# Attention scores from two fp32r parts in 32-row tiles, their rows built on the chip, and a single fp32 down projection

## Chip, cores and metric

The kernel runs on all 8 cores of one Trainium2 chip. Each core takes 2 of the 16 sequences; nothing is exchanged between cores. The time is the device time of the slowest core in microseconds. Engines are named TensorE (PE; PEld is its weight load), VectorE (DVE), ScalarE (ACT), GpSimd (POOL) and SyncE (SP).

## What is computed

`x` is [16, 512, 128] fp32. One layer: causal attention with 16 heads of 8 channels and rotary positions, residual and layer norm, then a mixture of 16 experts of width 64 plus a shared one of width 128, residual and layer norm.

```
qkv = x @ Wqkv + bqkv                      # [B, 512, 384]
q, k = rope(q), rope(k)                    # even/odd channel pairs
w = softmax(causal(q k^T / sqrt(8)))       # 16 heads, 512 x 512
x1 = layernorm(x + (w v) @ Wproj + bproj)
s = softmax(x1 @ gate_w.T)                 # 16 experts in 4 groups
c = s on the top 4 experts within the top 2 groups, 0 elsewhere
y = sum_e c_e * ((silu(x1 @ w1_e) * (x1 @ w3_e)) @ w2_e)
out = layernorm(x1 + y + (silu(x1 @ ws1) * (x1 @ ws3)) @ ws2)
```

The results have to stay close to fp32, since the choice of experts depends on them. Therefore products that matter are made from parts: a value is rounded to fp32r (`high`) and what is left is kept as a second part (`low`), and `product` (L886 to L890) adds high x high, high x low and low x high.

## The kernel before, in words

**Opening.** x (two batches of 512 tokens) arrives by DMA and is turned on TensorE. VectorE spreads the q and k weights into four column blocks (q, q with its pairs turned, k, k turned). `project` makes the four products for one batch, VectorE adds the bias and multiplies by the cosine or sine table (`rope`), and the two halves are added (`split_add`). The sum is split into three bf16 parts (`round_part` on ScalarE, `split_rest` and `split_last` on GpSimd for q and on VectorE for the first batch's k).

**Rows of scores.** The 16 heads are taken as 4 groups of 4, and with two batches there are NG = 8 groups j. A score product contracts over 72 rows: for 8 channels, each of the three parts of q against each of the three of k. To lay out these rows, every part is written to DRAM (`bounce_part`) and read back several times (`load_group`, `load_keys`) into `qs` and `ks`, 128 partitions by 4 heads by 512 tokens.

**Two passes.** The first pass (`score_first`, `reduce_first`) computes for every query tile the scores [128 queries, 128 to 512 keys] into a PSUM bank, and VectorE adds the mask and takes the row maximum (L1194). A group has 11 such units. The maxima are split into three bf16 parts (`split_max`, GpSimd), turned into rows on TensorE (item `m`), copied by ScalarE and written by a DMA on ScalarE's queue into the last three rows of `qs`; `ks` has -1 there. So the second pass (`score_second`) gives keys by queries with the maximum already taken off; ScalarE applies the exponential to [128, 1024] tiles, GpSimd zeroes the part above the diagonal, and `weigh` multiplies by v (with a column of ones for the sum) in fp32, four heads in four 32-column strips.

**Order.** Every engine walks the same hand-written schedule: slots (j, u) with u = 0..4, five second-pass units per group. `FIRST_ENDS` says how many first-pass units are issued up to each slot, two groups ahead; `ITEM_AT_SLOT` puts transposes, projections and maxima (all in the bank psM) into slots. From (7, 4) on the feed-forward part runs in chunks n of 128 hidden values (`hidden`, 18 chunks): silu on ScalarE, `gated` on VectorE, `weighted` by the expert's share c, which is spread over partitions through DRAM (`bounce_c`), a split into two parts (`high_hidden`, `low_hidden`), and three fp32r products in `down`. `WEIGHT_AT`, `HIGH_AT`, `DOWN_AT` give the chunk at which each is done, `WEIGHT_ON_VECTOR` and `LOW_ON_VECTOR` the engine. `WARM` is the number of products on zeroes that TensorE makes at four places of the opening while it would wait.

Of the kernel before, what the change touches and what calls it, by code (L numbers as in the profile page):

```python
# [28 lines left out]
BF16 = mybir.dt.bfloat16  # L29
# [12 lines left out]
SPLIT = 3  # L42
KROWS = SPLIT * SPLIT * D
MROW = P - SPLIT
# [13 lines left out]
BF16_MINUS_ONES = float(np.uint32(0xBF80BF80).view(np.float32))  # L58
# [4 lines left out]
A_UNITS = 11  # L63
UNITS = 5
FIRST_ENDS = [
    2, 4, 5, 6, 9,
    11, 13, 16, 18, 20,
    22, 25, 27, 29, 32,
    35, 37, 39, 40, 42,
    44, 46, 49, 52, 55,  # L70
    58, 59, 61, 63, 66,
    69, 70, 72, 74, 76,
    79, 82, 86, 88, 88,
    88, 88, 88, 88, 88,
    88, 88, 88, 88, 88,
# [6 lines left out]
C_END = C_LESS + NGRP * NGRP  # L82


def constants():
# [5 lines left out]
    channel_d = (np.arange(P) // HG) % D  # L91
    c[:, C_COS:C_COS + T] = np.cos(freqs)[channel_d // 2]
    c[:, C_SIN:C_SIN + T] = np.sin(freqs)[channel_d // 2]
    c[:, C_LESS - P:C_LESS] = np.triu(np.full((P, P), MASKED, np.float32), 1)
    c[:, C_LESS:C_END] = np.tril(np.ones((NGRP, NGRP), np.float32), -1).reshape(1, -1)
# [3 lines left out]
class Chain:  # L99
# [17 lines left out]
    (-1, 2): ("m", 0),  # L117
    (0, 1): ("m", 1),
    (1, 1): ("m", 2),
# [5 lines left out]
    (4, 1): ("m", 5),  # L125
# [5 lines left out]
    (6, 1): ("m", 7),  # L131
# [19 lines left out]
FIRST_HIDDEN_AT = (7, 4)  # L151

# [14 lines left out]
HIGH_AT = {0: [0], 4: [1], 5: [2], 6: [3], 8: [4], 9: [5], 10: [6], 11: [7], 12: [8, 9], 15: [10, 11], 16: [12, 13], 17: [14, 15], 18: [16, 17]}  # L167
DOWN_AT = {6: [0, 1, 2], 8: [3], 10: [4], 12: [5, 6, 7], 13: [8], 15: [9], 16: [10, 11], 17: [12, 13], 18: [14, 15, 16, 17]}
LAST_STEP = max(*DOWN_AT, *HIGH_AT, *WEIGHT_AT)

# [3 lines left out]
LOW_ON_VECTOR = (7, 8, 10, 11, 14, 16, 17)  # L174
# [7 lines left out]
def low_before(m):  # L182

    return sum((k in LOW_ON_VECTOR) == (m in LOW_ON_VECTOR) for k in range(m))

WARM = (6, 2, 1, 26)
# [4 lines left out]
WEIGHT_LOADS = 8  # L193
S_BUFS, SH_BUFS, A_BUFS, PART_BUFS = 3, 2, 6, 4
# [39 lines left out]
EARLY_UNITS = 16  # L234
FIRST_BANK = [n % 6 if n < EARLY_UNITS else n % 2 for n in range(A_UNITS * NG)]


def first_units(j, u):
# [5 lines left out]
def bank_read(n):  # L244

    return max((k + 1 for k in range(n) if FIRST_BANK[k] == FIRST_BANK[n]), default=0)


def layer_kernel(nc, x, wqkv, bqkv, wproj, bproj, gate_w, w1, w2, w3, ws1, ws2, ws3, consts, out):
    with ExitStack() as ctx:  # L250
# [3 lines left out]
        def sem(name):  # L254
# [4 lines left out]
        identb = sb("identb", [P, P], BF16)  # L259
        mask = sb("mask", [P, T])  # L260
        bcol = sb("bcol", [P, 4])
# [3 lines left out]
        gwrow = sb("gwrow", [NEXP, E])  # L265
        gwt = sb("gwt", [P, NEXP])
        less = sb("less", [P, C_END - C_LESS])
# [3 lines left out]
        assert 3 * NC1 * P <= (S_BUFS + SH_BUFS + A_BUFS) * T  # L271
        raw = [scratch[:, n * NC1 * P:(n + 1) * NC1 * P] for n in range(3)]
# [3 lines left out]
        high = [sb(f"w{n}h", [P, NC1 * P], F32R) for n in (1, 3, 2)]  # L276
        low = [sb(f"w{n}l", [P, NC1 * P], F32R) for n in (1, 3, 2)]
        (w1h, w3h, w2h), (w1l, w3l, w2l) = high, low
# [3 lines left out]
        qs = sb("qs", [P, G, HG * T], BF16)  # L282
        ks = sb("ks", [P, G, HG * T], BF16)

        sh = first_sh + [rows[:, g, half * 2 * T:half * 2 * T + 2 * T].bitcast(F32)
                         for rows in (qs, ks) for g in range(G) for half in range(HG // 2)]
        assert len(sh) == NCHUNKS
        v = [sb(f"v{b}", [P, TT, H, VCOLS]) for b in range(B)]
        mx = sb("mx", [P, G, HG, TT])
        mparts = sb("mparts", [P, SPLIT, HG * TT], BF16)  # L290
        mrest = sb("mrest", [P, HG * TT])
        mrows = sb("mrows", [SPLIT * HG * TT, P], BF16)
# [4 lines left out]
        noughts = probs[:, 0, 0, 0:T // 2].bitcast(BF16)  # L297
# [24 lines left out]
        with ExitStack() as ctx_early:  # L322
            def early(name, shape, dt=F32):
                return ctx_early.enter_context(nc.sbuf_tensor(name, shape, dt))

            x_in = [early(f"x_in{b}", [P, TT, E]) for b in range(B)]
            brow = early("brow", [2, E])
            brope = early("brope", [2, 2, P])
            cos = early("cos", [P, T])
            sin = early("sin", [P, T])  # L330
            wraw = early("wraw", [P, 3 * E])
            wrope = early("wrope", [P, 4, P])
            wropeh = early("wropeh", [P, 4, P], F32R)
            wropel = early("wropel", [P, 4, P], F32R)
# [6 lines left out]
            rest = early("rest", [P, 2, T])  # L341
            parts = early("parts", [P, 2, SPLIT, T], BF16)

# [7 lines left out]
        ah = [sb(f"ah{n}", [P, T], F32R) for n in range(PART_BUFS)]  # L351
        al = [sb(f"al{n}", [P, T], F32R) for n in range(PART_BUFS)]
        yt = sb("yt", [P, T])
        res = [sb(f"res{b}", [P, TT, E]) for b in range(B)]


        bounce_q = nc.dram_tensor("bounce_q", [B, G, SPLIT, D, HG * T], BF16, kind="Internal").ap()
        bounce_c = nc.dram_tensor("bounce_c", [B, NEXP, T], F32, kind="Internal").ap()
        bounce_k = nc.dram_tensor("bounce_k", [B, G, D, SPLIT, HG * T], BF16, kind="Internal").ap()

# [5 lines left out]
        psM = ctx.enter_context(nc.psum_tensor("psM", [P, T], F32))  # L366

        OPENING_BANK = {"q": psA[0][:, :], "qr": psA[1][:, :], "k": psB[0][:, 0:T], "kr": psB[0][:, T:2 * T],
                        "v": psB[1][:, 0:T]}
        OPENING_ORDER = list(OPENING_BANK)  # L370
        psBias = psB[1][:, T:2 * T]
        XT_BANK = [psM, psO]
# [118 lines left out]
        def split_rest(engine, ops, b, side):  # L491
            engine.wait_ge(part_ready[side][0], b + 1)
            if b:
                engine.wait_ge(part_ready[side][2], b)
# [931 lines left out]
```

## Time and profile before

| | us |
|---|---|
| three runs | 195.9 median, 193.98 to 196.33 |
| profiled execution, its own time | 193.88 |
| its span, slowest core (5) | 191.9; the cores lie between 188.1 and 191.9 |
| TensorE busy | 149.4 (78%) |
| VectorE busy | 138.4 (72%) |
| ScalarE busy | 88.4 (46%) |
| GpSimd busy | 96.2 (50%) |
| moved by DMA | 14.91 MB |

Busy times are those of the slowest core, within one execution. Matmuls are pipelined, so a busy TensorE is not one at its peak. The granted clock of TensorE is given as a share of 2.4 GHz. Views name lines of the kernel: L1194 is the reduction of scores, L1002 the first and L1024 the second score product, L1043 the product with v, L838 the exponential, L888 to L890 the three products of `product`.

### The profile page before, as it was taken

What the parts mean: (1) busy time and instruction counts of PE and PEld (TensorE: products, weight loads), DVE (VectorE), ACT (ScalarE), POOL (GpSimd) and SP (SyncE); (2) the same over time, 40 slices, a digit from 0 to 9 for tenths busy, and PEclk for the clock granted to TensorE, in tenths of its full rate; (3) what the DMA queues carried; (4) which work ended last, traced back from release to release, by engine and by line L of the source; (5) the groups of instructions that cost most, each with busy time, mean ns of one, the idle gap of its engine ahead of it and who ended that gap; (6) DMA issues with size and microseconds to landing.
All of it is one profiled execution on the core that took longest, in us unless ns stands there. A gap on an engine that the chain in (4) does not pass through costs nothing.

```text
span 191.9 us, 2822 instructions; the slowest of 8 cores (188.1 to 191.9 us)
## 1 busy us (share of the span) xinstructions
PE 149.4 (78%) x864; PEld 83.1 (43%) x864; DVE 138.4 (72%) x476; ACT 88.4 (46%) x129; POOL 96.2 (50%) x164
## 2 busy tenths in 40 slices
PE   7199940943789998989999999699659859975930
PEld 3078510310333433333345345288448548842610
DVE  4768940898599899898999817349946972855863
ACT  2133101210465977575745888555237614334231
POOL 8805701663065599844532674145715932516830
PEclk9859995585599999999999999999978969998585
DMA  4830337767904051414000000058400005960003
GB/s 103 202 53 20 121 78 190 175 203 190 227 12 123 4 128 13 113 21 108 3 3 4 0 6 0 7 152 185 103 0 0 2 6 131 173 141 0 0 0 109
DMA packets 14963, 14.91 MB, mean 78 GB/s; under 512 B 5682, under 2 KB 11332, under 8 KB 14948
## 3 DMA queue, kind: packets, MB, share of 16 engines
q1 hardware_dynamic: 14108, 13.46, 29.6%
q10 hardware_dynamic: 840, 1.28, 3.0%
q8 instruction: 7, 0.11, 0.3%
q14 instruction: 8, 0.07, 0.1%
HBM read 12.47 MB, written 2.16 MB: 76 GB/s over the span
## 4 chain that ended last, share of the span: by engine, by line
PE 34%; DVE 30%; DMA 17%; issue 6%; ACT 4%; POOL 4%; SPq 3%; ACTq 1%; DVEq 0%; POOLq 0%
DVE psA L1194 9%; PE psB L1024 7%; PE psA L1002 6%; PE psO L1043 6%; DMA probs<-bounce_c 5%; DMA ks<-bounce_k 3%; DMA qs<-mrows 3%; PE psM L894 2%; DMA bounce_k<-parts 2%; DMA wraw<-in_L_attn_Wqkv 2%; POOL al L549 2%; DVE psB L1194 2%; PE psM L899 2%; DVE mx L1194 2%; SPq L634 1%
## 5 line engine op out<-in xcount | busy, mean ns | idle before, releaser
L1194 DVE CUSTOM_DVE_ANT_0 psA<-psA,mask 128x384 f32<-128x384 f32 (+3 forms) x113 | 53.2, 520 | 14.8 <-PE psA L1002 14.1
L838 ACT ACTIVATE probs<-psB 128x1024 f32<-128x1024 f32 x40 | 40.6, 1028 | 23.5 <-PE psB L1024 23.3
L1002 PE MATMUL psA<-ks,qs 125*128 125x384 bf16 (+3 forms) x113 | 30.1, 330 | 11.5 <-DMA ks<-bounce_k 7.2
L665 POOL TENSOR_SCALAR_AFFINE_SELECT probs<-probs 128x256 f32<-128x256 f32 (+2 forms) x72 | 26.0, 383 | 23.2 <-ACT probs L838 23.0
L1024 PE MATMUL psB<-qs,ks 128*128 128x512 bf16 (+3 forms) x128 | 24.9, 308 | 2.6 <-DMA qs<-mrows 2.6
L1002 PEld LDWEIGHTS psA<-ks,qs 125*128 125x128 bf16 x113 | 9.5, 101 | 32.8 <-DVE mx L1194 18.2
L1043 PE MATMUL psO<-probs,v 128*9 128x512 f32 (+3 forms) x256 | 22.7, 435 | 0.0
L549 POOL TENSOR_TENSOR al<-scratch,ah 128x512 fp32r<-128x512 f32 x10 | 13.3, 1338 | 10.7 <-ACT ah L867 10.6
L1194 DVE DVE_READ_ACCUMULATOR2_ANT mx<- 128x1 f32 x128 | 18.3, 143 | 0.0
L1024 PEld LDWEIGHTS psB<-qs,ks 128*128 128x128 bf16 x128 | 11.3, 100 | 11.1 <-DMA qs<-mrows 3.2
L867 ACT CAST ah<-scratch 128x512 fp32r<-128x512 f32 x17 | 10.5, 619 | 10.8 <-POOL scratch L559 5.7
L888 PE MATMUL psO<-ah,w2h 128*128 128x512 f32 x18 | 8.9, 494 | 3.7 <-POOL al L549 3.3
L739 ACT CAST parts<-roped 128x512 bf16<-128x512 f32 x4 | 2.5, 618 | 19.2 <-issue 11.6
L857 ACT ACTIVATE scratch<-psB 128x512 f32<-128x512 f32 x12 | 7.2, 598 | 6.0 <-PE psB L890 5.8
L495 POOL TENSOR_TENSOR rest<-roped,parts 128x512 f32<-128x512 f32 x3 | 3.5, 1159 | 10.9 <-ACT parts L739 10.9
L559 POOL TENSOR_TENSOR scratch<-qs,probs 128x512 f32<-128x512 f32 x6 | 7.7, 1285 | 1.3 <-DMA probs<-bounce_c 1.3
L890 PE MATMUL psO<-ah,w2l 128*128 128x512 f32 x18 | 8.1, 447 | 0.0
L889 PE MATMUL psO<-al,w2h 128*128 128x512 f32 x18 | 8.0, 446 | 0.0
L559 POOL TENSOR_TENSOR scratch<-ks,probs 128x512 f32<-128x512 f32 x3 | 3.8, 1283 | 7.8 <-DMA probs<-bounce_c 7.8
L1043 PEld LDWEIGHTS psO<-probs,v 128*9 128x9 f32 x256 | 4.1, 88 | 7.3 <-issue 7.1
L888 PEld LDWEIGHTS psO<-ah,w2h 128*128 128x128 f32 x18 | 3.9, 218 | 7.5 <-POOL al L549 5.0
L677 POOL CAST mparts<-mx 128x16 bf16<-128x16 f32 x8 | 1.6, 197 | 11.0 <-DVE mx L1194 10.9
(191 smaller groups left out, 318.0 us busy)
## 6 DMA issues: line engine op xcount, KB each, us to landing
probs<-bounce_c SPq DMA_DIRECT2D x4, 640.0 KB, 9.3
qs<-bounce_q SPq DMA_DIRECT2D x8, 288.0 KB
scratch<-in_L_ffn_w SPq DMA_DIRECT2D x3, 512.0 KB, 6.6
ks<-bounce_k ACTq DMA_DIRECT2D x12, 96.0 KB
ks<-bounce_k SPq DMA_DIRECT2D x12, 96.0 KB
probs<-bounce_c SPq DMA_DIRECT2D x4, 256.0 KB, 4.6
bounce_q<-parts SPq DMA_DIRECT2D x6, 128.0 KB
bounce_k<-parts SPq DMA_DIRECT2D x6, 128.0 KB, 3.6
```

The source lines that it names most:

```text
L549: ops.tensor_tensor(al[m % PART_BUFS][:, :], hidden_values(m), ah[m % PART_BUFS][:, :].bitcast(F32), ALU.subtract).then_inc(al_ready[m in ...
L559: ops.tensor_tensor(a[m % A_BUFS], sh[m], chosen[b][:, ch, :], ALU.mult).then_inc(a_ready[m in WEIGHT_ON_VECTOR], 1)
L665: return nc.gpsimd.affine_select(out=ap, in_=ap, compare_op=ALU.is_ge, fill=0.0, base=0, pattern=[[0, heads], [1, P]], channel_multiplier=-1)
L838: nc.scalar.activation(probs[:, j % 2, u, :], psB[(UNITS * j + u) % 2][:, :], ACT.Exp, scale=SCALE).then_inc(exp_done, 1)
L867: nc.scalar.copy(ah[m % PART_BUFS][:, :], hidden_values(m)).then_inc(ah_ready, 1)
L888: nc.tensor.matmul(dst, weights_h, right_h, start=start, stop=False)
L889: nc.tensor.matmul(dst, weights_h, right_l, start=False, stop=False)
L890: return nc.tensor.matmul(dst, weights_l, right_h, start=False, stop=stop)
L1002: last = nc.tensor.matmul(bank[:, width * i:width * i + width], qs[0:MROW, g, T * h + P * qt:T * h + P * qt + P], ks[0:MROW, g, T * h:T * ...
L1024: last = nc.tensor.matmul(psB[n % 2][:, col:col + T - P * kt], ks[:, g, at + P * kt:at + P * kt + P], qs[:, g, at + P * kt:at + T], start= ...
L1043: last = nc.tensor.matmul(psO[32 * h:32 * h + VCOLS, P * kt:T], v[j // G][:, kt, HG * (j % G) + h, :], probs[:, j % 2, unit, at:at + T - P ...
L1194: last = nc.vector.tensor_tensor_reduce(out=scores_at, in0=scores_at, in1=mask[:, T - width:T], scale=1.0, scalar=MASKED, op0=ALU.add, op1 ...
```

## The change

It replaces four things, and refits the schedule tables to them.

1. *Inputs laid out by the host.* x also comes turned, the q/k weights come as four column blocks with four bias columns, the gate turned, the expert weights in the layout in which they are used. The loads are shared between SP's and ScalarE's queues.
2. *Scores.* q and k are each two fp32r parts. A row tile of 32 partitions holds one head: three combinations of 8 channels and two rows for the maximum, 26 rows. The rows are built by selector products (a 0/1 matrix times the high and the low part) and copied out of PSUM by ScalarE, which adds -1 in the maximum rows of k. Nothing of it goes through DRAM. A first-pass fill is (query tile 3), (tiles 2 and 0) or (tile 1) of one head: 12 fills a group in two PSUM banks. The second pass takes the heads in pairs from different row tiles. The maxima have two parts, and their rows are written by two DMAs on SP's queue.
3. *Down projection.* One fp32 product per chunk; the split of the hidden values is gone.
4. *Warm-up.* `noughts` is fp32 with 512 columns; `WARM` is ten products ahead of the opening.

```diff
-SPLIT = 3
-KROWS = SPLIT * SPLIT * D
+COMBOS = 3
+KROWS = COMBOS * D
+MPARTS = 2
-A_UNITS = 11
+FILLS = 3 * HG
 FIRST_ENDS = [
-    2, 4, 5, 6, 9,
-    11, 13, 16, 18, 20,
+    3, 6, 8, 10, 12,
+    13, 15, 16, 18, 19,
...
-    (-1, 2): ("m", 0),
+    (-1, 1): ("m", 0),
-    (6, 1): ("m", 7),
+    (6, 3): ("m", 7),
...
+ROWS_AT = {(-2, 0): [2, 3], (-2, 1): [4, 5], (-2, 2): [6, 7], (-2, 3): [8, 9, 10, 11], (-2, 4): [12, 13, 14, 15]}
-DOWN_AT = {6: [0, 1, 2], 8: [3], 10: [4], 12: [5, 6, 7], 13: [8], 15: [9], 16: [10, 11], 17: [12, 13], 18: [14, 15, 16, 17]}
+DOWN_AT = {4: [0], 5: [1], 6: [2], 7: [3], 8: [4], 9: [5], 10: [6], 11: [7], 12: [8], 15: [9], 16: [10, 11], 17: [12, 13],
+           18: [14, 15, 16, 17]}
-LOW_ON_VECTOR = (7, 8, 10, 11, 14, 16, 17)
-WARM = (6, 2, 1, 26)
+WARM = (10, 1)
-        noughts = probs[:, 0, 0, 0:T // 2].bitcast(BF16)
+        noughts = probs[:, 1, 0, 0:T]
...
+            def load_mrows(j):
+                sp.wait_ge(item_free, item_no("m", j))
+                for part in range(MPARTS):
+                    sp.dma_start(qs[j // G][KROWS + part:P:32, j % G, :].bitcast(F32),
+                                 mrows[HG * TT * part:HG * TT * (part + 1), :]).then_inc(mrows_loaded, 16)
...
+            def copy_rows(n):
+                act.wait_ge(rows_turned, n + 1)
+                bank = ROW_BANK[b][n % 2]
+                if side:
+                    nc.scalar.activation(ks[b][:, g, :], bank, ACT.Identity, bias=kbias).then_inc(rows_ready, 1)
+                else:
+                    nc.scalar.copy(qs[b][:, g, :], bank).then_inc(rows_ready, 1)
...
+            high_qk(0, 0)
+            high_qk(0, 1)
+            for n in range(2 * G):
+                copy_rows(n)
+                if n == 3:
+                    high_qk(1, 0)
+            high_qk(1, 1)
+            for n in range(2 * G, 4 * G):
+                copy_rows(n)
+            for n in range(2):
+                high_weights(n)
             copy_mrows(0)
...
+            def turn_rows(n):
+                pe.wait_ge(low_ready[side], b + 1)
+                if at >= 2:
+                    pe.wait_ge(rows_ready, n - 1)
+                rows, bank = slice(32 * g, 32 * g + 32), ROW_BANK[b][n % 2]
+                nc.tensor.matmul(bank, sel[rows, 2 * side, :], qk_high[rows, b, side, :], start=True, stop=False)
+                nc.tensor.matmul(bank, sel[rows, 2 * side + 1, :], qk_low[rows, b, side, :],
+                                 start=False, stop=True).then_inc(rows_turned, 1)
             pe.wait_ge(noughts_ready, 1)
+            keep_warm(psB[1][:, 0:T], WARM[0])
...
+            def score_first(n):
+                if n >= 2:
+                    pe.wait_ge(a_reduced, n - 1)
+                rows = slice(32 * h, 32 * h + KROWS)
+                for qt in ((3,), (2, 0), (1,))[kind]:
+                    width = P * (qt + 1)
+                    last = nc.tensor.matmul(psA[n % 2][:, at:at + width], qs[j // G][rows, j % G, P * qt:P * qt + P],
+                                            ks[j // G][rows, j % G, 0:width], start=True, stop=True)
...
+                def score(h, kt, col):
+                    rows = slice(32 * h, 32 * h + BROWS)
+                    return nc.tensor.matmul(psB[n % 2][:, col:col + T - P * kt], ks[j // G][rows, j % G, P * kt:P * kt + P],
+                                            qs[j // G][rows, j % G, P * kt:T], start=True, stop=True)
+                if u < 2:
+                    score(2 * u, 0, 0)
+                    last = score(2 * u + 1, 0, T)
...
+                    score(0, 2, 0)
+                    score(2, 2, T).then_inc(kt2_first, 1)
+                    pe.wait_ge(kt2_first, j + 1)
+                    score(1, 2, 256)
+                    last = score(3, 2, T + 256)
...
-                product(psO[:, :], w2h[:, at], w2l[:, at], ah[m % PART_BUFS][:, :], al[m % PART_BUFS][:, :],
-                        start=first, stop=last).then_inc(y_added, 1)
+                nc.tensor.matmul(psO[:, :], w2s[:, at], hidden_values(m), start=first, stop=last).then_inc(y_added, 1)
```

`SIDE_AT_SLOT`, `SIDE_AT_CHUNK`, `WEIGHT_AT` and `WEIGHT_ON_VECTOR` stay. The keys and queries of both batches now have buffers of their own.

## Rows read from the trace of the kernel before

**Rows 1.** Chain of waits by time, opening: start us, us, what.

```profile
1.82 4.34 DMA wraw<-in_L_attn_Wqkv
...
11.51 0.43 PE psA L889
...
15.32 0.24 PE psB L889
...
15.83 0.76 DVE rope_sin L1154
...
18.29 0.63 ACT parts L739
...
21.47 4.49 DMA bounce_k<-parts
...
27.11 6.33 DMA ks<-bounce_k
...
34.12 0.70 DVE psA L1194
...
41.23 0.19 DVE psB L1194
...
43.34 5.46 DMA qs<-mrows
```

**Rows 2.** Windows: length; PE, PEld, DVE, ACT, POOL busy (instructions); clock, DMA share, GB/s.

```profile
33.45:48.85 15.40, 8.96 (x28) 2.82 (x28) 12.97 (x52) 2.11 (x4) 8.33 (x11) 0.61 0.78 191
48.85:104.20 55.35, 52.03 (x388) 21.91 (x389) 49.64 (x211) 36.27 (x44) 31.03 (x80) 0.97 0.26 62
104.20:123.50 19.30, 18.01 (x165) 8.51 (x168) 11.23 (x61) 14.52 (x19) 9.25 (x24) 1.00 0.01 3
123.50:157.30 33.80, 26.16 (x131) 20.60 (x120) 25.19 (x67) 17.25 (x29) 18.98 (x15) 0.92 0.27 63
157.30:172.10 14.80, 14.28 (x60) 10.80 (x58) 8.02 (x22) 5.67 (x10) 3.88 (x3) 0.96 0.70 146
172.10:183.20 11.10, 7.90 (x18) 4.69 (x18) 6.71 (x8) 3.59 (x6) 8.55 (x13) 0.69 0.00 0
```

**Rows 3.** The page's costliest groups: busy us, mean ns | idle before.

```profile
L1194 DVE CUSTOM_DVE_ANT_0 psA<-psA,mask 128x384 f32<-128x384 f32 (+3 forms) x113 | 53.2, 520 | 14.8 <-PE psA L1002 14.1
```

**Rows 4.** Chain of waits by time, the last transfer.

```profile
162.31 9.73 DMA probs<-bounce_c
```

**Rows 5.** Timeline of TensorE, opening: start us, us, what.

```profile
1.24 2.74 PE L946 MATMUL psA<-probs 128*128 128x512 bf16 x6 [1.24 <-DVE probs L1115]
...
15.63 1.05 PE L899 MATMUL psB<-wraw,xt 128*128 128x128 f32 x8
```

**Rows 6.** Groups by line and shape: busy us, mean ns | idle before.

```profile
L1024 PEld LDWEIGHTS psB<-qs,ks 128*128 128x128 bf16 x128 | 11.3, 100 | 11.1 <-DMA qs<-mrows 3.2 <-issue 2.1 <-ACT probs L838 0.9
...
L1043 PE MATMUL psO<-probs,v 128*9 128x512 f32 x64 | 8.4, 595 | 0.0
...
L1043 PE MATMUL psO<-probs,v 128*9 128x128 f32 x64 | 3.2, 275 | 0.0
...
L889 PEld LDWEIGHTS psB<-xl,w1h 128*128 128x128 f32 x12 | 2.4, 201 | 0.4
```

**Rows 7.** Timeline in the attention stage.

```profile
66.51 1.16 ACT L847 CAST w3h<-scratch 128x1152 fp32r<-128x1152 f32 x1
...
102.45 0.73 ACTq L815 DMA_DIRECT2D qs<-mrows  x1
...
104.72 0.33 PEld L1024 LDWEIGHTS psB<-qs,ks 128*128 128x128 bf16 x3 [0.17 <-DMA qs<-mrows]
```

**Rows 8.** Who waited for whom: us, times, longest us.

```profile
PEld psO L1043 <- issue: 7.1, 31, 0.3
```

**Rows 9.** Timeline of VectorE, normalisation of the second batch.

```profile
133.31 1.01 DVE L524 TENSOR_TENSOR small<-small 128x4 f32<-128x4 f32 x1
...
139.20 0.16 DVE L524 TENSOR_TENSOR small<-small 128x4 f32<-128x4 f32 x1
```

More of the change, by code:

```diff
@@ L556, in weighted @@
             engine.wait_ge(sh_ready, m + 1)
-            if m >= A_BUFS and not is_shared(m - A_BUFS):
-                wait_low(engine, m - A_BUFS)
+            user = m - A_BUFS
+            while user >= 0 and is_shared(user):
+                user -= A_BUFS
+            if user >= 0:
+                engine.wait_ge(y_added, user + 1)
             ops.tensor_tensor(a[m % A_BUFS], sh[m], chosen[b][:, ch, :], ALU.mult).then_inc(a_ready[m in WEIGHT_ON_VECTOR], 1)
-        def load_keys(engine, b, g):
-            rows = bounce_k[b, g].rearrange("d s n -> (d s) n")
-            for a in range(SPLIT):
-                engine.dma_start(ks[a * SPLIT * D:(a + 1) * SPLIT * D, g, :], rows).then_inc(qk_loaded[g], 16)
         block = ctx.enter_context(nc.Block())
@@ L625, in _ @@
+            for j in range(NG):
+                load_mrows(j)
             for b in range(B):
@@ new lines, in score_second @@
+                if u < 2:
+                    score(2 * u, 0, 0)
+                    last = score(2 * u + 1, 0, T)
+                elif u < 4:
+                    for i in range(2):
+                        score(2 * u - 4 + i, 1, T * i)
+                    for i in range(2):
+                        last = score(2 * u - 4 + i, 3, T * i + 384)
+                else:
+                    score(0, 2, 0)
[3 more added lines that the diff above has]
+                    last = score(3, 2, T + 256)
@@ L1068, in _ @@
                         score_second(j, u)
-                    units = first_units(j, u)
-                    for n in units[:1]:
-                        score_first(*divmod(n, A_UNITS))
+                    fills = first_fills(j, u)
+                    for n in fills[:1]:
+                        score_first(n)
                     if u == UNITS - 1 and (j, u) in ITEM_AT_SLOT:
@@ L1075, in _ @@
                         weigh(j - 1, u)
-                    for n in units[1:]:
-                        score_first(*divmod(n, A_UNITS))
+                    for n in fills[1:]:
+                        score_first(n)
+                    for n in ROWS_AT.get((j, u), ()):
+                        turn_rows(n)
                     if u < UNITS - 1 and (j, u) in ITEM_AT_SLOT:
@@ new lines, in _, with clear_outputs, reduce_first @@
+            for name in ("q", "qr", "k", "kr"):
+                rope(1, name)
+            dve.wait_ge(mask_loaded, 16)
+            def clear_outputs():
+                dve.wait_ge(rows_ready, 2 * G)
+                nc.vector.memset(psO[:, :], 0.0).then_inc(psO_clear, 1)
+            def reduce_first(n):
+                j, fill = divmod(n, FILLS)
+                kind, h = divmod(fill, HG)
+                dve.wait_ge(a_scored, n + 1)
+                at = 0
+                for qt in ((3,), (2, 0), (1,))[kind]:
+                    width = P * (qt + 1)
+                    scores_at = psA[n % 2][:, at:at + width]
```

633 lines of the change are left out of this document (260 added, 373 removed).

## Prediction

> **What bounds the kernel now.** I read the chain of waits first, for the opening. The two q/k parts leave for DRAM and come back: the last write takes 4.49 us, the last read of keys 6.33 us [rows 1], and between the last q/k product (ends 15.8) and the first reduction of scores (34.12) lie 18.3 us, of which TensorE does almost nothing useful. Then 7.3 us of reductions for group 0 pass (to 41.4), the maxima are turned into rows, and these rows travel for 5.46 us beside the expert weights; only at 48.85 can the second pass begin [rows 1, 2].
> The windows by stage come next. From 48.85 to 104.2 VectorE is busy 49.64 of 55.35 us, 90%: the reductions (113 + 15 tiles, each with its accumulator read) set the pace [rows 2, 3]. From 104.2 to 123.5 no reductions are left, VectorE falls to 11.23 of 19.3 us and TensorE (18.01) with ScalarE (14.52) carries the stage. The rest is the feed-forward part: 33.8 us up to the second batch's routing result, 14.8 us in which its weights are spread through DRAM (the last transfer is 9.73 us of the chain [rows 4]), 11.1 us in which the last weighted chunks are split and multiplied, with the clock at 0.69, and 8.7 us of final normalisation and store [rows 2].
> Profiled execution: 193.88 us, 1.98 around its span of 191.9. The median of the three runs is 195.9, 1.0% above it. The sum is made against 193.88 and scaled at the end.
>
> **Opening.** x arrives turned, the weights in rotated columns with bias columns, so the transposes, the spreading of the weights and the bias turn go. What replaces them as the first hold is the warm-up: `WARM` goes from six bf16 products to ten of *fp32* (`noughts` is now fp32, 512 columns). No full-width fp32 product of 512 columns is in the trace. The nearest rows are the narrow products of probabilities and values: 595 ns at 512 columns and 275 at 128, so 0.83 ns a column, two cycles at 2.4 GHz, and each product is two instructions (64 for 32) [rows 6]. That makes 0.85 us a product at 2.4 GHz and 1.71 at 1.2, so ten are 8.5 to 17.1 us. In the trace TensorE ran at 1.2 (0.43 us a product) through the unbroken work that began at 10.6, and had 2.4 (0.24) by 15.3 [rows 1]. Begun at 1.4 us (now 1.24 [rows 5], behind a smaller memset), I take three products at the low level and seven at the high one: TensorE is free at 12.5 (bounds 9.9 and 18.5). The weights landed at 6.2 [rows 1] and a rounding, a subtraction and a second pair cost about 2 us, so data wait for TensorE. Twelve fp32r products at 0.24 end at 15.3, which is hardly earlier than now (15.8). The gain lies behind that.
> VectorE after the first product (13.4): four rotations of 0.76, two sums of 0.70 (what a 512-wide tile takes it), then ScalarE's rounding of 0.63 and a subtraction of 0.70 for k [rows 1]: 4.4 + 1.3 = 5.7, and 0.6 for a meeting with GpSimd (below): 19.7. Selector products 0.5, the value products of both batches 2 x 1.05 [rows 5]: first score at 22.3, first reduction at 22.7, against 34.12. No DRAM row is in that.
> New on the path: sixteen ScalarE evictions of rows (ScalarE takes 0.63 for 128x512 [rows 1]). Fourteen of them and two roundings from 20.8 on are 10.1 us: 31; the roundings of two weight blocks (1.16 each [rows 7]) are queued ahead of the copy of the maxima: 33.4; group 0's reductions (7.3 us) have ended at 30.0 and its two-part split (two GpSimd instructions less) is hidden under that. Copy 0.27, then two DMAs on SP's queue instead of one on ScalarE's. The bulk loads ahead of them in SP's queue (about 3 MB) have been issued by 9 us, and at the 191 GB/s of the window at 33.45 [rows 2] have landed by about 20, so the 5.46 us is not the price, it is the upper bound; the lower is 2.3, from an issue at 102.45 to the wait that ends at 104.72 [rows 7]. With 0.5 for the second issue: second pass starts at 36.6 to 36.9. **Gain 12.0 us** (18.2 with the warm-up at its lower bound would still be held by ScalarE's evictions, so 13; 5.8 at the upper).
>
> **Attention, 48.85 to 123.5 (74.65 us).** VectorE's work is the same columns. Before the second pass 19 of 96 fills are reduced (1.58 groups), now 20 of 88 (1.82); slots of j=0 to 5 then hold 5.92 groups of reductions instead of 6.18, j=6 holds 0.5 more. A group is 7.3 us [rows 1], so j=0..5 fall from 49.64 to 47.7 busy, and j=6 rises by 3.7. TensorE gets lighter: products of unit pairs lie in different row tiles and PSUM banks. For it counts bf16 spacing by columns: a group's second pass is 5120 columns, 2.1 us, and half of it would go, about 1 us a group less 0.4 for the new wait `kt2_first` inside unit 4. Against it: a weight load of fp32r is 201 ns where bf16 has 100 [rows 6]. What lightening TensorE gives is only VectorE's idle share: from 90% to 92% busy makes j=0..5 51.9 us (gain 3.4). j=6 gets longer by 0.5 (its VectorE work is then 9.8), and the last maxima leave TensorE at (6,3) instead of (6,1): exp, copy of outputs, copy of rows and 2.8 us of DMA against two slots of 1.6 leave a new wait of 1.0. The DMA of the rows leaves ScalarE's queue, which saves it 0.73 us a group [rows 7] where it has slack (36.27 of 55.35 busy [rows 2]): nothing. The six banks of the first 16 units become two, so the first fills wait for VectorE, which is their pace anyway: nothing. **Gain 2.0 us** (bounds -6 and +7).
> Here the rows show 0.23 us of TensorE's own "issue" ahead of the value products, 31 times, 7.1 us [rows 8]. The Trainium skill, TensorEngine Tiling (Array Packing), Key Properties, says that changing the tiling mode drains the engine. That speaks against this change: transposes and maxima rows, which now share the scores' full-array mode, would each lie between two switches. What that makes is rival B, priced from the row.
>
> **Feed-forward, 123.5 to 157.3.** The high/low split of the hidden values goes (ScalarE 17 roundings, GpSimd 10 and VectorE 7 subtractions). ScalarE has slack there; the gain is on VectorE, whose small instructions stand while GpSimd reads: 1.01 us at 133.31 under GpSimd's split, 0.16 for the same instruction at 139.20 with GpSimd idle [rows 9]. Five of them on the normalisation and routing chain are under a split: 5 x 0.9 = 4.5; weighted products that move up will hit two of these, and `DOWN_AT` now puts down(3), 0.85 us of fp32, ahead of the logits. **Gain 2.0** (0 to 4.5). The single fp32 down product is 0.85 us against 3 x 0.235 = 0.70 [rows 1, 6]: 18 x 0.15 = 2.7 us of TensorE, hidden behind VectorE here and behind the 14.8 us of transfer (12.7 of work), and bare in the tail.
> **Transfer, 157.3 to 172.1:** unchanged, DMA ends it. **Tail:** GpSimd's weighted chunk 1.26, then five fp32 down products. At 2.4 GHz 4.3 us, at 1.2 8.6; the window's 0.69 [rows 2] says some of each, so two low, three high: 6.0. 172.1 + 1.3 + 6.0 = 179.4 against 183.2. **Gain 3.8** (1.3 to 5.6).
>
> **Sum:** 12.0 + 2.0 + 2.0 + 3.8 = 19.8; 193.88 - 19.8 = 174.1; scaled by 195.9/193.88, **176 us**.
>
> **Rivals.**
> *A. The warm-up never reaches 2.4 GHz*: 6.1 us later: 182. For it: the first six products of the trace run at the low rate [rows 5]; against it, they are only 2.7 us long.
> *B. TensorE sets attention.* Two switches for each of 18 items of the attention stage at 0.23, 8.3 us, no overlap of row tiles, and the longer loads: gain 2 becomes a loss of 6: 184. TensorE's 52.03 busy of 55.35 [rows 2] speaks for it.
> *C. Row tiles overlap in both passes and VectorE runs at 97%*: 5 us more: 171.
> *D. Slower.* Place: fp32r products narrower than 512 columns, of which the trace has none. If they cost what fp32 does (four cycles a column), 6144 columns of a group in both passes cost 7.7 us more, 0.6 of it slack: 8 x 7.1 = 57 us: 233. It decides from about two cycles a column on, where the whole gain is eaten. Against it: fp32r at 512 runs at bf16's rate.
> *E. The opening does not shorten as said*: the evictions with their waits on two banks take 1.1 us each instead of 0.63: 6.6 us later, 183.
>
> **Chances:** forecast 0.52, A 0.11, B 0.14, C 0.12, D 0.05, E 0.06. The forecast's own range is 171 to 181. The range of 168 to 187 holds A, B, C and E with some of the bounds added, and leaves out D and combinations. A measurement of this kernel tells 2% from no change: faster (below 192) 0.91, same 0.03, slower 0.06 (D, and B with D's milder forms).
>
> **What would show it.** Right: the first score between 20 and 24 us, the second pass at 35 to 39, warm-up products spaced 0.85 after about 6 us; VectorE over 90% busy in j=0..5; the last weighted-chunk transfer followed within 8 us by the final sum. Wrong: the warm-up past 15 us (A); VectorE waiting on TensorE's first pass more than the present 14.1 us [rows 3], and idle "issue" before every item (B); score products narrower than 512 with a mean above 500 ns (D); ScalarE unbroken to 38 us (E).

## The result, and the profile after

Slower: 231.0 us (median of four runs, 229.6 to 234.5) against 195.0 beside it, a ratio of 1.181 (95% interval 1.169 to 1.193). I had forecast 176, with 168 to 187 as the range; the time lies far outside. The profiled execution took 232.4 us with a span of 230.6. In some executions the cores of one die run slower, at a lower clock, than those of the other; ratios leave these executions out, a time without a ratio is the median of all, and 4b and the first kernel of experiment 6 have no other.

The page after, its clock row and its costliest score groups (busy us, mean ns | idle before, releaser):

```profile
PEclk9999655555555555555555555555589999999796
...
L1103 DVE CUSTOM_DVE_ANT_0 psA<-psA,mask 128x512 f32<-128x512 f32 (+3 forms) x128 | 60.8, 512 | 46.7 <-PE psA L903 45.0
L903 PE MATMUL psA<-ks,qs 24*128 24x384 f32 (+3 forms) x128 | 57.1, 566 | 7.6 <-DVE mx L1103 7.5
...
L961 PE MATMUL psO<-probs,v 128*9 128x512 f32 (+3 forms) x256 | 39.2, 715 | 0.0
...
L927 PE MATMUL psB<-qs,ks 26*128 26x512 f32 (+3 forms) x128 | 35.4, 582 | 0.7
```

And its windows by stage, columns as in [rows 2]:

```profile
21.80:45.70 23.90, 16.36 (x55) 10.24 (x55) 13.51 (x48) 11.76 (x19) 10.04 (x8) 0.57 0.01 2
45.70:147.00 101.30, 95.36 (x447) 42.28 (x446) 61.09 (x248) 41.36 (x49) 24.43 (x64) 0.50 0.01 2
147.00:164.50 17.50, 16.65 (x76) 8.75 (x77) 4.99 (x29) 7.05 (x10) 4.85 (x9) 0.50 0.01 1
164.50:192.70 28.20, 26.22 (x131) 16.73 (x130) 16.57 (x46) 12.82 (x19) 10.54 (x8) 0.93 0.34 76
```

The clock row is the first thing to read. It shows 2.4 GHz up to about 23 us (the first warm-up instructions stand 0.86 us apart and the later ones 0.43, so by this spacing TensorE was at 1.2 GHz until about 5 us). Then it falls, and through the whole of attention is granted 0.50, that is 1.2 GHz, though it is busy 95.36 of 101.3 us. Before, the same stage had 0.97 at 52.03 busy of 55.35 [rows 2]. Everything else follows: VectorE, which set the pace at 90% busy, is down to 60% and waits 45.0 us for first-pass scores where it had waited 14.1 [rows 3]. The value products, whose shape the change leaves alone, went from 595 ns [rows 6] to 1040 at 512 columns.

I cut both spans at two marks: the first product of the second pass, and the start of the last exponential.

| us | first mark | between | after it | span |
|---|---|---|---|---|
| before | 48.85 | 69.97 | 73.1 | 191.9 |
| after | 45.74 | 114.15 | 70.7 | 230.6 |
| difference | -3.1 | +44.2 | -2.4 | +38.7 |

So the opening and the feed-forward part gained, less than forecast, and attention lost 44 us.

The timeline of the opening after (start us, us, what):

```profile
21.77 0.50 PE L903 MATMUL psA<-ks,qs 24*128 24x512 f32 x2
...
24.07 0.59 ACT L675 CAST qs<-psM 128x512 fp32r<-128x512 f32 x1 [3.49 <-PE psM L864]
...
36.98 1.27 ACT L673 ACTIVATE ks<-psB,selkb 128x512 fp32r<-128x512 f32 x2 [0.79 <-PE psB L864]
38.14 1.15 ACT L694 CAST w1h<-scratch 128x1152 fp32r<-128x1152 f32 x1
...
39.36 2.62 POOL L576 TENSOR_TENSOR w1l<-scratch,w1h 128x1152 fp32r<-128x1152 f32 x1 [7.04 <-ACT w1h L694]
41.92 0.20 POOL L596 CAST mparts<-mx 128x16 fp32r<-128x16 f32 x1
...
45.74 0.79 PE L927 MATMUL psB<-qs,ks 26*128 26x512 f32 x2
```

The first score comes at 21.77, as forecast (22.3). The fourteen evictions that follow run, with two roundings among them, from 24.07 to 38.14. Behind them stand the weight roundings, and GpSimd's subtraction of a weight block sits ahead of its split of the maxima. Group 0's reductions end at 34.3, but the split begins only at 41.92. The second pass starts at 45.74, 9 us later than forecast.

### The profile page after: what moved, and what is told of

It is laid out like the page before. It is cut to its first block, busy times and chain, and to the rows that moved or that the text cites. A ratio compares the mean times of both kernels' runs of the same rounds, so it can differ in the third digit from the quotient of the medians.

```text
span 230.6 us, 2673 instructions; the slowest of 8 cores (218.2 to 230.6 us)
## 1 busy us (share of the span) xinstructions
PE 199.4 (86%) x852; PEld 104.1 (45%) x852; DVE 126.9 (55%) x458; ACT 86.4 (37%) x120; POOL 63.1 (27%) x114
## 4 chain that ended last, share of the span: by engine, by line
PE 59%; DVE 17%; issue 11%; DMA 4%; POOL 3%; ACT 3%; SPq 1%; ACTq 0%; POOLq 0%; DVEq 0%
PE psA L903 16%; PE psO L961 16%; PE psB L927 8%; PE psM L794 5%; DVE psA L1103 4%; DMA xt<-in_xt 4%; PE psO L1015 3%; PE psM L799 2%; POOL scratch L512 2%; PE psB L863 2%; DVE small L486 1%; POOL w1l L576 1%; PE psM L821 1%; DVE x L1164 1%; DVE late_sh L1297 1%
## 5 line engine op out<-in xcount | busy, mean ns | idle before, releaser
L1103 DVE CUSTOM_DVE_ANT_0 psA<-psA,mask 128x512 f32<-128x512 f32 (+3 forms) x128 | 60.8, 512 | 46.7 <-PE psA L903 45.0
L903 PE MATMUL psA<-ks,qs 24*128 24x384 f32 (+3 forms) x128 | 57.1, 566 | 7.6 <-DVE mx L1103 7.5
L903 PEld LDWEIGHTS psA<-ks,qs 24*128 24x128 f32 x128 | 30.2, 294 | 42.7 <-DVE mx L1103 39.3
L961 PE MATMUL psO<-probs,v 128*9 128x512 f32 (+3 forms) x256 | 39.2, 715 | 0.0
L582 POOL TENSOR_SCALAR_AFFINE_SELECT probs<-probs 128x256 f32<-128x256 f32 (+1 forms) x56 | 23.7, 441 | 52.4 <-ACT probs L758 52.4
L927 PE MATMUL psB<-qs,ks 26*128 26x512 f32 (+3 forms) x128 | 35.4, 582 | 0.7
L1015 PE MATMUL psO<-scratch,w2s 128*128 128x512 f32 x34 | 18.7, 657 | 5.6 <-DVE scratch L512 3.1
L927 PEld LDWEIGHTS psB<-qs,ks 26*128 26x128 f32 x128 | 18.0, 296 | 9.8 <-issue 5.5
L512 POOL TENSOR_TENSOR scratch<-late_sh,probs 128x512 f32<-128x512 f32 x9 | 12.9, 1440 | 21.8 <-DMA probs<-bounce_c 19.2
L848 PE MATMUL psB<-probs 128*128 128x512 f32 x20 | 10.5, 686 | 1.5 <-DVE probs L1037 1.5
## 6 DMA issues: line engine op xcount, KB each, us to landing
probs<-bounce_c SPq DMA_DIRECT2D x4, 640.0 KB, 10.3
scratch<-in_w SPq DMA_DIRECT2D x2, 576.0 KB, 11.9
xb<-in_x SPq DMA_DIRECT2D x2, 256.0 KB, 11.9
```

The source lines that it names most:

```text
L512: ops.tensor_tensor(a[m % A_BUFS], sh[m], chosen[b][:, ch, :], ALU.mult).then_inc(a_ready[m in WEIGHT_ON_VECTOR], 1)
L582: return nc.gpsimd.affine_select(out=ap, in_=ap, compare_op=ALU.is_ge, fill=0.0, base=0, pattern=pattern + [[1, P]], channel_multiplier=-1)
L848: nc.tensor.matmul(bank[:, :], noughts[:, 0:P], noughts, start=True, stop=True)
L903: last = nc.tensor.matmul(psA[n % 2][:, at:at + width], qs[j // G][rows, j % G, P * qt:P * qt + P], ks[j // G][rows, j % G, 0:width], star ...
L927: return nc.tensor.matmul(psB[n % 2][:, col:col + T - P * kt], ks[j // G][rows, j % G, P * kt:P * kt + P], qs[j // G][rows, j % G, P * kt: ...
L961: last = nc.tensor.matmul(psO[32 * h:32 * h + VCOLS, P * kt:T], v[j // G][:, kt, HG * (j % G) + h, :], probs[:, j % 2, unit, at:at + T - P ...
```

## The experiments

The theory after the result: a score product that holds only one 32-row tile of the array does not keep TensorE at 2.4 GHz, however unbroken the work is. Rivals: the fp32r form itself; waits of TensorE that lower its clock; or something else in the new order of work.

**1. Both score passes over the whole array.**

```diff
-                rows = slice(32 * h, 32 * h + KROWS)
+                rows = slice(0, P)
...
-                    rows = slice(32 * h, 32 * h + BROWS)
+                    rows = slice(0, P)
```

> The changed kernel, but both score passes contract over all 128 partitions instead of one head's 32-row tile (the scores then mix four heads; everything else is as it is, the count and the columns of the products too). Row-tile theory (products that fill 32 of 128 rows do not hold the clock up): granted clock above 0.9 in attention, time 172 to 185 although no pair of products overlaps any more. Format theory (fp32r operands lower it, whatever the rows): clock stays at 0.50 and the lost overlap costs 1 us a group: 235 to 245. Waiting theory (TensorE's short stops between fills lower it): clock stays at 0.50, 235 to 245.

Profiled at 207.9 us (a second run 215.5). Its windows:

```profile
21.80:46.00 24.20, 20.73 (x60) 12.72 (x59) 10.59 (x38) 11.24 (x18) 5.44 (x5) 0.57 0.00 1
...
60.00:120.00 60.00, 54.77 (x384) 32.52 (x382) 48.80 (x202) 32.36 (x39) 17.97 (x48) 0.97 0.01 3
```

From 60 to 120 us the clock is back at 0.97 by nothing but the number of rows. The time came down by 23 us, and not to 172 to 185: the opening's clock stayed at 0.57, and attention still took 87.0 us between the marks, at a mean clock of 0.90. Two questions were left: what holds the opening low, and what else attention pays.

**2. The kernel before, the bf16 score products of each pass cut to one tile of 32 rows.**

```diff
-            qs[0:MROW, g, ...], ks[0:MROW, g, ...]
+            qs[0:32, g, ...], ks[0:32, g, ...]          # first pass
...
-            ks[:, g, at + P * kt:...], qs[:, g, at + P * kt:...]
+            ks[96:P, g, at + P * kt:...], qs[96:P, g, ...]   # second pass
```

> The kernel before, bf16, same products and columns, but the first pass contracts over partitions 0 to 31 only and the second over 96 to 127 (it leaves out most of the score rows). Row-tile theory: the clock falls from 0.97 to about 0.5 in attention and the time grows by 35 to 55 us to 230 to 250. Format theory and waiting theory: nothing changes, 193 to 197.

230.5 us, ratio 1.183 (1.173 to 1.192): the loss of the whole change, in the old kernel, in bf16, with the old order of work.

```profile
53.00:145.00 92.00, 89.79 (x455) 28.18 (x455) 54.85 (x227) 44.26 (x53) 36.50 (x93) 0.50 0.12 29
```

TensorE is busy 98% of this window at half its clock. The format, the new order and waiting all fall as causes of the low clock.

**3. Row counts side by side.** The warm-up after the change is replaced by blocks of back-to-back products, as the expectation lists them:

```diff
-            keep_warm(psB[1][:, 0:T], WARM[0])
+            block(40, full, filler)
+            block(40, quads[0:1], filler)
+            block(40, full, filler)
+            block(80, quads, filler)
...
```

> After the change, with sixteen blocks of back-to-back products of constant data (128x512 out unless said) ahead of the first q product, in place of the ten fp32 ones; nothing else is altered. The blocks, with 40 to 80 products each: 1 all 128 rows bf16; 2 one tile of 32 rows bf16; 3 all rows; 4 the four 32-row tiles in turn (80); 5 all; 6 64 rows; 7 all; 8 96 rows; 9 all; 10 all rows fp32r; 11 four 32-row tiles in turn, fp32r (80); 12 all bf16; 13 128 rows and 32 rows in alternation (60); 14 all; 15 all rows but 32 columns of weights; 16 all. Row-tile theory (what the products hold of the array's 128 rows decides the level): block 2 ends at 1.2 GHz (0.43 us a product), block 4 and 11 stay at 2.4 since four tiles run together (80 products in 4.3 to 9 us), 96 rows stay at 2.4, 64 rows are the open case. Rival (any unbroken work keeps 2.4, and what the attention lacked was unbroken work): every block after the first stays at 2.4, 0.21 us a product, block 2 too. Second rival (the fp32r form itself): block 10 falls as well as 11, block 2 and 4 stay. Time of the whole: 231 plus 130 to 200.

One run, 382.0 us, 151 more than the change. Windows inside the blocks: the first of whole-array products, then block 2 (one 32-row tile), block 3 (whole array again), 4 (four tiles in turn), 6 (64 rows), 8 (96 rows), 10 (fp32r), 11 (fp32r, four tiles), 13 (128 and 32 rows in alternation), 15 (all rows, 32 columns of weights). The second line is the start of block 2:

```profile
10.00:13.00 3.00, 3.00 (x15) 1.37 (x14) 0.69 (x1) 0.62 (x1) 0.61 (x1) 1.00 0.95 261
14.00:18.00 4.00, 4.00 (x20) 1.74 (x19) 0.00 (x0) 0.00 (x0) 0.00 (x0) 1.00 0.74 227
20.00:24.00 4.00, 4.00 (x11) 1.39 (x10) 0.00 (x0) 0.00 (x0) 0.00 (x0) 0.50 0.19 73
25.00:30.00 5.00, 5.00 (x13) 1.48 (x12) 0.00 (x0) 0.00 (x0) 0.00 (x0) 0.50 0.00 0
38.00:42.00 4.00, 4.00 (x77) 1.97 (x80) 0.00 (x0) 0.00 (x0) 0.00 (x0) 1.00 0.00 0
52.00:60.00 8.00, 8.00 (x38) 3.40 (x37) 0.00 (x0) 0.00 (x0) 0.00 (x0) 1.00 0.00 0
69.00:77.00 8.00, 8.00 (x39) 3.64 (x38) 0.00 (x0) 0.00 (x0) 0.00 (x0) 1.00 0.01 2
86.00:94.00 8.00, 8.00 (x37) 6.57 (x37) 0.00 (x0) 0.00 (x0) 0.00 (x0) 1.00 0.00 0
95.00:99.00 4.00, 4.00 (x71) 3.88 (x74) 0.00 (x0) 0.00 (x0) 0.00 (x0) 1.00 0.01 4
110.00:124.00 14.00, 14.00 (x45) 4.11 (x44) 0.00 (x0) 0.00 (x0) 0.00 (x0) 1.00 0.00 1
137.00:144.00 7.00, 7.00 (x34) 3.18 (x33) 0.00 (x0) 0.00 (x0) 0.00 (x0) 1.00 0.00 0
```

TensorE never pauses here, and yet in the block of 32-row products (13.8 to 26.6) the clock goes from 1.00 to 0.50: 20 products in 4 us at first, then 11. It comes back in the block of whole-array products behind. Four 32-row tiles in turn run at 77 products in 4 us, nearly four times the 20 of one tile at the same clock. They show 1.00 throughout, in bf16 and in fp32r, but each of these two blocks is over after 4.2 to 4.4 us, and the one-tile block too still had 1.00 for its first 4 us (it fell between 18 and 19). So that four tiles in turn hold the clock is not shown. 64 and 96 rows, whole-array fp32r, and 32 columns of weights on all rows keep 1.00 through blocks of over 8 us. So does the alternation of 128 and 32 rows, through 19 us: half the products in it are the ones that lose the clock alone. The Trainium skill, TensorE: Matmul & The Clock Gate, The HAM clock gate, has a monitor of how busy TensorE has been set the clock. By engine time these blocks are all equally busy, so a reader who takes "busy" from the busy rows of a profile, as I did, expects no fall; the blocks differ in the rows that a product fills.

The window at 110 us prices a change of tiling mode: 45 products in 14 us, 0.31 us each against 0.21, so 0.10 us for a change from 128 to 32 rows or back. Rival B named the drain at a mode switch after the Trainium skill, TensorEngine Tiling (Array Packing), Key Properties. The trace agrees that a switch costs time, at less than half the 0.23 us that I put on it.

**4. Which products, and how much of them.**

```diff
+  nc.tensor.matmul(psB[n % 2][:, 0:512], filler[:, 0:P], filler[:, 0:512], ...)   # 4a: ahead of each unit
...
-                rows = slice(32 * h, 32 * h + KROWS)        # 4b: first pass alone
+                rows = slice(0, P)
...
-  sel[rows, 2 * side, :], qk_high[rows, b, side, :]         # 4c: selectors alone
+  sel[:, g, 2 * side, :], qk_high[:, b, side, :]
```

4a, filler products: 

> The changed kernel with one bf16 product on zeroes, 128 rows by 512 columns, ahead of each of the 40 second-pass units, into the bank that the unit then overwrites. Row-tile theory, if this much full-array work is enough: clock above 0.9, 8.5 us of TensorE more, of which VectorE hides most: 174 to 184. If it is not enough, or if the format or the stops decide: clock 0.5 and 40 x 0.43 = 17 us more on a bound TensorE: 240 to 250.

4b, first pass alone: 

> After the change, only the first score pass contracts over all 128 partitions (its maxima are then those of sums over four heads, and the output isn't the reference's); the second pass keeps its 32-row tiles. Row-tile theory with the whole of the work counted together: in attention the row-tiled products are now about a third of TensorE's work instead of two thirds; if that is enough the clock is above 0.9 and, with the second pass's tiles running in pairs, the time is below the 207.9 of the run with both passes full: 190 to 200. If any stretch of row-tiled products drops the clock, it stays at 0.5 and the time is 225 to 240.

4c, selector products alone: 

> After the change, with only the selector products contracting over all 128 partitions (a selector of its own for each group, zero outside the group's 32 rows; result unchanged). Row-tile theory: attention's score products stay in 32-row tiles, so its clock stays 0.5; only the opening can gain: 224 to 231, and 231 if the opening's low clock came of waiting. A time under 200 would mean that the selectors alone threw TensorE into the low clock and that it never got out, and the theory would fall.

4a: 248.0 us (241.8 to 252.8). Even the fastest execution is 10.7 us above the change. On the slowest core the clock stayed at 0.50 from 48 to 155 us; in the same execution the other seven show 0.53 to 0.64 there.

4b: 241.7 us (238.3 to 244.1), and the cores of the profiled execution differ. Core 1, which ends last, at 236.6:

```profile
60.00:120.00 60.00, 58.14 (x233) 25.53 (x233) 30.24 (x122) 19.93 (x23) 10.89 (x29) 0.50 0.01 2
120.00:145.00 25.00, 24.35 (x130) 12.03 (x122) 14.62 (x55) 10.41 (x14) 5.76 (x17) 0.67 0.01 2
```

Cores 2, 5 and 6 leave the low clock earlier: core 2 has 0.50 up to 100 us, 0.99 in the 20 us behind and 1.00 in the next 20. These three end at 217.3 to 219.8, as early as the best core of the change (218.2). So with one pass full the clock can come back in attention, but not on every core, and the time is that of the slowest. Whether 4b is slower than the change is not shown.

4c: 232.5 us, clock 0.76 instead of 0.57 in 21.8 to 46 us and 0.50 in attention.

Neither share of full products brought the level above 0.9 that my lower readings of 4a and 4b wanted. Yet the alternation in experiment 3 held 1.00 with half of its products full, and 4b came back on three cores: how large a share is enough, and what it hangs on besides, stays open.

**5. Scores and selectors over the whole array.** Experiment 1 with the selector edit of 4c.

> After the change, both score passes contract over all 128 partitions (so each score is the sum over four heads and the output isn't the reference's), and the selector products do too, with a selector of its own for each group, zero outside the group's 32 rows (this part leaves the rows as they are). If the low clock of 24 to 56 us in the run with full score passes came of the 32-row selector products, it is above 0.9 in the opening too, the second pass begins at 37 to 40 us instead of 46, and the time is 8 to 10 us below that run's 207.9: 198 to 200. Rival: it came of TensorE's waiting for evictions and maxima (the kernel before falls at the same place with other products); then the clock in 24 to 46 us stays near 0.57 and the time 206 to 209.

```profile
21.80:46.00 24.20, 17.07 (x71) 11.70 (x71) 15.98 (x58) 12.34 (x21) 13.07 (x10) 0.91 0.01 2
```

202.0 us in the one run, 5.8 below experiment 1 (8 to 10 expected); clock 0.91 in 21.8 to 46 us, where it had 0.57. The second pass begins at 44.07 instead of 51.67, and not at 37 to 40. The opening's low clock here was that of the selector products, then, and not of waiting. Waiting may do it elsewhere: the kernel before has 0.61 from 33.45 to 48.85, where its score products fill 125 rows and TensorE is busy 8.96 of 15.40 us [rows 2]. Mark to mark attention takes 88.3 us (the expectation of experiment 7 calls the second mark the end of the last exponential; 132.37 is its start). That is 18.3 more than before, at a mean clock of 0.88 where before had 0.97, so a part of it is still the clock.

**6. Tiles of 64 rows.** If 64 rows hold the clock, a version with two heads to a tile would be a way out.

```diff
-                rows = slice(32 * h, 32 * h + KROWS)
+                rows = slice(64 * (h % 2), 64 * (h % 2) + 64)
...
+                    for c in range(2):
+                        last = nc.scalar.activation(qs[b][:, c, g, :], bank, ACT.Identity, scale=selkb[:, 4 * P + 1 + c:4 * P + 2 + c])
```

> After the change, with whole-array selector products as in the run before, and both score passes contracting over 64 rows instead of 32 (neighbouring heads in the two halves of the array; each score is then the sum over two heads, so the output isn't the reference's). Row theory, by the block of 64-row products that stayed at 2.4 GHz: clock above 0.9 in attention, and as two neighbours can run together, TensorE is less of a bound there than in the run with 128 rows (202.0, 53.5 busy of 60 us): 184 to 196. Rival: 64 rows keep the level only in an unbroken stream, and with the waits of the attention TensorE falls to 1.2 GHz as with 32: 222 to 235.

> A version that computes the reference: after the change, each score product over 64 rows, with the queries of each row group in two copies in which the other heads' rows are zero (8 more evictions on ScalarE, 4 row transfers for a group in place of 2), selectors over the whole array. Row theory: clock above 0.9 in attention; the second pass begins at 44 to 47 us (8 evictions of 0.6 us more, four of them ahead of it), attention takes 74 to 82 us, the rest 66 as after: 186 to 196. Rival, low clock in 64 rows: 225 to 237.

> As the run before, and the two weight roundings of ScalarE and the first weight subtraction of GpSimd are moved behind the split and copy of group 0's maxima (in the run with all products full GpSimd's subtraction ended at 40.39, the split behind it at 40.9, and the second pass began at 44.07). If this queueing sets the start of the second pass, it begins 2 to 4 us earlier and the time is 2 to 4 us below that of the run without it. Rival: the delay is the reductions' (they end near 40) and nothing changes, within 1 us; or the roundings now sit ahead of the first exponentials and the time goes up 1 to 2 us.

The last two lines of the edit are of the second and third kernel only. They make two copies of the queries, each with the other head's rows times 0.

212.7 us for the sums over two heads. The versions that compute the reference: 217.0 (ratio 1.123, 1.114 to 1.132), and 213.7 (1.102, 1.094 to 1.110) with the weight roundings behind the maxima. Windows of the one at 217.0:

```profile
21.80:42.00 20.20, 13.60 (x56) 7.21 (x55) 10.52 (x38) 15.17 (x25) 5.20 (x5) 0.99 0.00 1
42.00:60.00 18.00, 12.54 (x45) 8.54 (x45) 12.77 (x51) 6.28 (x9) 11.06 (x15) 0.50 0.01 2
60.00:80.00 20.00, 18.38 (x136) 8.39 (x134) 16.33 (x69) 12.08 (x15) 6.65 (x18) 0.93 0.01 4
80.00:100.00 20.00, 18.73 (x114) 7.78 (x114) 12.82 (x52) 8.60 (x11) 4.79 (x15) 0.77 0.01 2
```

Neither theory was right. The unbroken stream of 64-row products held 2.4 GHz, and the same rows in attention go up and down. Waits alone do not tell the stretches apart (TensorE is busy 18.38 of 20 us at 0.93 and 18.73 at 0.77); what does stays open. Moving the roundings is worth about 3 us (the two intervals just do not touch) and brings the second pass from 49.11 to 46.92 in the profiled executions, so the queueing on GpSimd and ScalarE was a real part of the late start.

**7. What attention pays beside the clock.** Experiment 5 with queries, keys and maxima held in bf16.

```diff
-        qs1 = sb("qs1", [P, G, T], F32R)
-        ks1 = sb("ks1", [P, G, T], F32R)
+        qs1 = sb("qs1", [P, G, T], BF16)
+        ks1 = sb("ks1", [P, G, T], BF16)
...
```

> As the run with all score and selector products over the whole array, but with the rows of queries, keys and maxima held in bf16 instead of fp32r (scores over four heads' rows and with less precision, so the output isn't the reference's). In that run the clock was high and attention still took 88.3 us from the first product of the second pass (44.07) to the end of the last exponential (132.37), against 70.0 before (48.85 to 118.82). Format theory: fp32r weight loads took 193 to 215 ns there against 98 to 101 in bf16 before, and a score product 341 to 361 ns against 300; over 256 products that is 10 to 15 us, so the last exponential ends at 117 to 123 and the time is 186 to 192. Rival (the order of the work after the change, with reductions that start behind rows made one group at a time, is what takes longer): format changes nothing, 199 to 204.

190.1 us, ratio 0.975 (0.969 to 0.981). First mark 43.09, last exponential at 121.08: 78.0 us, 10.3 less than with fp32r. The mean clock between the marks is 0.93 here and 0.88 there, so the 10.3 holds some clock too. The groups by line, experiment 5 first, then this one:

```profile
L932 PEld LDWEIGHTS psB<-qs,ks 128*128 128x128 f32 x128 | 23.5, 215 | 4.5 <-PE psB L932 2.1 <-issue 1.1 <-DMA qs<-mrows 0.6
L908 PE MATMUL psA<-ks,qs 128*128 128x512 f32 (+3 forms) x128 | 39.4, 376 | 7.9 <-DVE mx L1108 7.8
```

```profile
L933 PEld LDWEIGHTS psB<-qs,ks 128*128 128x128 bf16 x128 | 11.8, 102 | 7.9 <-PE psB L933 2.7 <-DMA qs<-mrows 0.7 <-issue 0.6
L909 PE MATMUL psA<-ks,qs 128*128 128x512 bf16 (+3 forms) x128 | 32.8, 318 | 8.6 <-DVE mx L1109 8.4
```

An fp32r weight load takes 215 ns where bf16 takes 102, and a score product (the mean is the same in both passes) 376 instead of 318: with one load for each product of at most 512 columns, the load is not all hidden. The Trainium skill, TensorE: Matmul & The Clock Gate, Weight-path perf modes, has the fast weight load, about twice as fast, switched on for 128 weights that are not FP32; the two rows agree, with fp32r on the slow side.

**8. The down projection alone.** The kernel before, with the one fp32 product per chunk and no split of the hidden values; nothing else of the change.

```diff
-                product(psO[:, :], w2h[:, at], w2l[:, at], ah[m % PART_BUFS][:, :], al[m % PART_BUFS][:, :],
-                        start=first, stop=last).then_inc(y_added, 1)
+                nc.tensor.matmul(psO[:, :], w2s[:, at], hidden_values(m), start=first, stop=last).then_inc(y_added, 1)
```

> The kernel before with the changed down projection alone: one fp32 product per chunk at the changed kernel's chunk numbers, no split of the hidden values, no rounding of the down weights. By the prediction's terms (2.0 before the transfer, 3.8 behind it) it is 5.8 us faster: 187 to 192. Rival: TensorE's longer products (0.85 for 0.70) stand bare and the chain on VectorE gives nothing back: 195 to 198.

188.4 us, ratio 0.967 (0.962 to 0.971), and it computes the reference. Its tail on TensorE:

```profile
170.97 6.26 PE L1093 MATMUL psO<-scratch,w2s 128*128 128x512 f32 x10 [3.94 <-POOL scratch L562]
177.74 0.77 PE L1108 MATMUL psA<-identf,yt 128*128 128x128 f32 x4 [0.52 <-DVE yt L1262]
```

The last exponential starts at 118.64, as before; what follows takes 67.3 us of its 185.9 instead of 73.1. This version beats both kernels.

## Why the prediction was wrong

**The step that failed is the attention term**, "gain 2.0 (bounds -6 and +7)", which measured a loss of 44.2. It had no line for the clock, which was 0.50 between the marks instead of 0.97. I carried [rows 2]'s 0.97 into a stage whose products fill 24 or 26 rows of 128, and every bound and rival was priced at 2.4 GHz (A alone asked about the clock, and only in the warm-up). Experiments 2 and 3 show the mechanism without the rest of the change. I asked whether TensorE would stay *busy*; it did, and lost the clock all the same.

**A second term in it was mis-sized.** Fp32r weight loads of 201 ns against 100 [rows 6] were named "against it" and given no microseconds in the forecast; B had them in its 184. With the array full the format cost 10.3 us of attention (experiment 7 against 5); how much of that is the loads and how much the clock that moved with them, no run separates. And even in bf16 the new order took 78.0 us where the term said about 68: there is no overlap of tiles when the array is full, and the clock was 0.93; how much is which stays open too. Adding up from the change: rows of the array and what hangs on them 29.0 us (231.0 to the one run at 202.0), format 11.9 (202.0 to 190.1). What is left, as spans of the profiled executions, is 188.0 against the 172.1 of my sum: the start 6.3 late, attention 10 longer, the rest 0.4 shorter.

**Opening, gain 12.0, measured 3.1: right up to the first score.** Warm-up free at 11.4 (12.5 forecast), last q/k product of the first batch ended at 14.8 (15.3), first score 21.77 (22.3), first reduction 22.4 (22.7). The error is the chain from there to the second pass: forecast 36.8, measured 45.74, and still 43.09 in the best variant. Fourteen evictions at 0.63 did not follow each other from 20.8. The selector products of the next group stand on TensorE behind a score that waits for VectorE, so ScalarE idled 3.49 us to 24.07, 3.3 later than forecast. From there the evictions and two roundings took 14.1 us instead of 10.1, about 0.9 for each eviction with its waits. That is rival E's mechanism, which I gave 0.06, at a part of its price (1.1 each, 6.6 in all); in these products, too, TensorE had the low clock. Second, I put GpSimd's split of the maxima under the roundings and overlooked its weight subtraction of 2.62 us ahead of it in the queue: the experiment that moved roundings and subtraction gained about 3. The input layout and the warm-up were never run alone.

**Feed-forward and tail, gain 2.0 + 3.8 = 5.8:** right in sum. The part alone gained 5.8 us behind the last exponential (73.1 to 67.3); experiments 5 and 7 show 67.9 and 66.9. After the change it is 70.7; the stage is entered at a clock of 0.50, which is the likely reason.

**The rivals.** A did not happen. B had the right engine: TensorE sets attention, VectorE waits 45.0 us. Its price was not right: the mode switch is 0.10 us, and the clock was missing. C: two tiles do run together (two products of 512 columns at L927 take 0.79 us at the low clock, what one alone takes at L903), but this could not pay for half the clock. D's number, 233, is close to the measured 231, and by accident: it wanted narrow fp32r products at four cycles a column. That would be 480 ns more at 384 columns (an estimate: 384 columns, three cycles more, 2.4 GHz), and in the first pass these took 419 ns in experiment 5 against 363 in bf16 before, 128 columns 232 against 235. The sign that I had named for D, a mean above 500 ns in products narrower than 512, appeared (566 at 256 columns and 664 at 384, L903) and would have "confirmed" it; only the clock row tells the two apart.

## What to carry to other kernels

Before packing small contractions into row tiles, ask how many rows of the array are filled over a stretch, not how busy TensorE is. 32-row products, one tile at a time or two, left it at 1.2 GHz at 94 to 98% busy, and the partial remedies did not pay: fillers made the kernel slower still, and one full pass brought the clock back on some cores only. Four tiles in turn, each with a PSUM bank of its own, are the arrangement to try, but 4 us of it do not show that it holds the clock. Price weight loads wherever each load serves one short product: in fp32r they took 215 ns and in bf16 102. And when a change bundles independent parts, each part deserves its own run; here one part alone was worth 3.3% and was buried under a loss of 18%.

## What the runs showed of the hardware

- One 32-row tile in an unbroken stream: clock 1.00 for the first 4 us (20 products of 512 columns), then 0.50 (0.43 us a product). Four tiles in turn: 77 products in 4 us, clock 1.00 for the 4.2 us that the block lasts.
- 128 and 32 rows in alternation keep 1.00 through 19 us, as do 128 rows with 32 columns of weights through 9.
- 64 rows keep 1.00 through 9 us of unbroken stream, and swing between 0.50 and 0.93 in attention.
- A change between 128-row and 32-row products costs about 0.10 us at 2.4 GHz.
- An fp32 product of 128x512 took 0.86 us once the clock was up, in two instructions; fp32r products ran at bf16's pace (37 in 8 us).
